# Gated cross-attention, LSTM-like cell and mixture of experts on eight cores: experts with the activations stationary and split weights streamed, and TensorE without its implied waits

## The chip, the cores and the metric

The kernel runs as one program on the 8 cores of one Trainium2 chip. The metric is the device time in microseconds of the slowest core. The kernel before took 296.07 us (median of 3 runs, 295.57 to 296.23).

## What is computed

The reference, cut to what matters here. `x` is (8, 100, 256), the context is (8, 361, 192). The first feed-forward block is a scan over the 8 batches, so its cell state runs through all of them.

```python
x = x + tanh(g_xattn[0]) * xattn0(layernorm(x), ctx)        # 8 heads of 64, context of 361
x = x + tanh(g_ffn[0])   * scan_ffn(layernorm(x))           # c carried from batch to batch
x = x + tanh(g_xattn[1]) * xattn1(ctx, layernorm(x), mask)  # 4 heads, 361 + 100 keys
x = x + tanh(g_ffn[1])   * moe(layernorm(x))

def moe(flat):                                              # 32 experts of width 128, best 4 of 32
    scores = softmax(flat @ router_w.T + router_bias)
    topk_scores, topk_idx = top_k(scores, 4); topk_scores /= topk_scores.sum()
    h = silu(einsum('nd,ehd->neh', flat, gate_w)) * einsum('nd,ehd->neh', flat, up_w)
    expert_out = einsum('neh,edh->ned', h, down_w)
    out = (take(expert_out, topk_idx) * topk_scores).sum(axis=1)
    return out + (silu(flat @ sgate_w.T) * (flat @ sup_w.T)) @ sdown_w.T   # shared expert of 512
```

## The kernel before

Every core computes the first attention and the scan for all 8 batches, since the state runs through them, and keeps its own batch (`choose_x`, `choose_t` on GpSimd, line 393 on). The second attention and the experts it computes for its own batch alone, 100 rows of 256. What is written here of a core holds for all of them.

**Rounds.** The first attention is 32 steps, `p` from 0 to 31, two heads each; four steps (c = 0 to 3) make a round, one round for each batch b, so round 7 is p = 28 to 31. In a step TensorE turns the two heads' probabilities (`turn`, line 504), works off the jobs of `around0(p, 0)`, makes the scores of the next step (`score0`, line 531), the values of this one (`values0`, line 513), and the jobs of `around0(p, 1)`. A job (`beside`, line 584) is a projection of a later batch, a gate of the scan ("gf", "gi", "gc"), the turned inverse sums ("ot"), the output projection ("wo") or, in round 7, the keys of the second attention ("kv"); jobs share PSUM banks in a ring, and ScalarE and VectorE empty them. After p = 31 come the jobs of `AFTER0`: gc(6), kt(0), kt(1), wo(7), kt(2), x1(7) and the three gates of batch 7. I call that the last chain: each of its steps needs the one before. The order on each engine is written out by hand; nothing plans it.

**Matmuls.** The first attention's large products are in fp32r with both operands split in a high and a low part: `product` (line 495) issues high x high, high x low and low x high into one bank, one TensorE instruction each. Transposes are fp32 and take one instruction in the trace. Other matmuls are plain fp32, which the trace shows as two instructions each.

**Experts.** 36 blocks of width 128 (32 experts and 4 of the shared one) are 9 groups of 4, each with 1.5 MB of weights (gate, up, down parts of `PART` columns in one `w_raw` tile). `gate_up(g)` has the weights stationary and the activations `yT` streamed, 100 columns at a time, 16 matmuls for a group, so that the hidden values come out with the width on the partitions, as `down(g)` wants them. ScalarE makes silu (line 1026), VectorE the product with "up" (line 1314). `down(g)` (line 838) makes 100 x 256 for each expert in a bank of its own, and VectorE adds it to `Xo`, weighted by the router (`add_expert`, line 1328). The router's logits come first (line 822), and its softmax and best four run on VectorE and ScalarE beside the first groups.

**Weights.** Group 0 is loaded early. The other eight loads wait on the SP queue until the values of round 7 and wo(7) are done, and the last one until the second attention is done with the tile that it goes to. Each group has a `w_raw` tile of its own.

**Waits.** An instruction of TensorE carries one wait; what more waits a place has go into semaphore instructions ahead of it.

Of the kernel before, what the change touches and what calls it, by code (L numbers as in the profile page):

```python
# [28 lines left out]
EARLY_GROUPS = 2  # L29
BIG = 1e30  # L30
# [48 lines left out]
def build(nc, x, consts_in, ctx, ctx_t, mask, rows, w0, wo0, wffn, wlat, wctx, wo1, wrt, wmoe, ident_in, out):  # L79
# [7 lines left out]
    with ExitStack() as stack, ExitStack() as early, ExitStack() as late:  # L87
# [93 lines left out]
        xnT0 = [sb(n, [128, KD, 2 * S], R, early) for n in ("xnT0H", "xnT0L")]  # L181
        Wo0 = [sb(n, [128, 4, D], R, early) for n in ("Wo0H", "Wo0L")]
        qT0 = [sb(n, [128, 2, 4, 2 * S], R, early) for n in ("qT0H", "qT0L")]
# [5 lines left out]
        w_raw += [sb(f"w_raw{i}", [128, 3 * PART], F, late) for i in range(EARLY_GROUPS, NGROUPS)]  # L189
# [13 lines left out]
        yT = sb("yT", [128, KD, S], F, late)  # L203
# [8 lines left out]
        sil = sb("sil", [128, 2, GROUP * S], F, late)  # L212
        hid = PTs
# [3 lines left out]
        SLOT = [0] + list(range(2, NGROUPS)) + [1]  # L217

        def part(g, p):
# [16 lines left out]
                 "gate_d", "up_d", "sild", "hidd", "downd", "summed"]  # L236
# [6 lines left out]
         logd, lsub, lexp, w_done, gate_d, up_d, sild, hidd, downd, summed) = (sems[n] for n in names)  # L243
# [3 lines left out]
        ld_we = [sem(f"ld_we{g}") for g in range(NGROUPS)]  # L247

# [44 lines left out]
        GATE, UP, DOWN = [bank[4], bank[5]], [bank[6], bank[7]], [bank[0], bank[1], bank[2], bank[3]]  # L293
        SUMS = 1 + NE
# [4 lines left out]
        def _(sp):  # L299
# [9 lines left out]
            def load_group(g):  # L309
                sp.dma_start(w_raw[SLOT[g]][:, :], wmoe[g, :, :]).then_inc(ld_we[g], 16)  # L310

# [42 lines left out]
            sp.wait_ge(summed, SUMS)  # L354
# [128 lines left out]
        def _(pe):  # L483
# [47 lines left out]
            def score0(p):  # L531

                b, c = divmod(p, H0 // 2)
                if c % 2 == 0:
                    emptied(("q", b - b % 2, c // 2))
                emptied(("k", b, c))
                if p:
                    pe.wait_ge(expd, 2 * p)
# [44 lines left out]
            def beside(key):  # L583
# [235 lines left out]
            pe.wait_ge(yt_v, 1)  # L819
            pe.wait_ge(yt_a, 1)  # L820
            for k in range(KD):
                m = pe.matmul(bank[2][0:S, 0:NE], yT[:, k, :], Wrt[:, k, :], start=k == 0, stop=k == KD - 1)
            m.then_inc(logd, 1)

            def gate_up(g):

                pe.wait_ge(ld_we[g], 16)
                for p, (dst, ready, left) in enumerate(((GATE[g % 2], gate_d, sild), (UP[g % 2], up_d, hidd))):
                    w = part(g, p)
                    if g >= 2:  # L830
                        pe.wait_ge(left, g - 1)
                    for e in range(GROUP):
                        for k in range(KD):
                            at = (k * GROUP + e) * 128
                            m = pe.matmul(dst[:, e * S:(e + 1) * S], w[:, at:at + 128], yT[:, k, :], start=k == 0, stop=k == KD - 1)  # L835
                    m.then_inc(ready, 1)

            def down(g):
                w = part(g, 2)
                pe.wait_ge(hidd, g + 1)  # L840
                shared = g == NGROUPS - 1
                for e in range(GROUP):
                    if g and not (shared and e):
                        pe.wait_ge(summed, (g - 1) * GROUP + e + 1)
                    dst = DOWN[0 if shared else e]
                    m = pe.matmul(dst[0:S, 0:D], hid[:, g % 2, e * S:(e + 1) * S], w[:, e * D:(e + 1) * D],  # L846
                                  start=not shared or e == 0, stop=not shared or e == GROUP - 1)
                    if not shared or e == GROUP - 1:
                        m.then_inc(downd, 1)


            pe.wait_ge(pt1_a, 2)
            pe.wait_ge(pt1_v, 2)
            gate_up(0)
            gate_up(1)
            for g in range(NGROUPS):
                down(g)
                if g + 2 < NGROUPS:
                    gate_up(g + 2)

        @block.scalar
        def _(act):
# [156 lines left out]
            copy(yT[:, 1, :], YT[1][:, 0:S]).then_inc(yt_a, 1)  # L1019
            act.wait_ge(lsub, 1)  # L1020
            act.activation(logit[:, :], logit[:, :], ACT.Exp).then_inc(lexp, 1)
            def gated(g):
# [3 lines left out]
                act.activation(sil[:, g % 2, :], GATE[g % 2][:, 0:GROUP * S], ACT.Silu).then_inc(sild, 1)  # L1026

            for g in range(NGROUPS):
                gated(g)

        @block.vector
        def _(dve):
# [130 lines left out]

            dve.wait_ge(ld_x, 32)
# [17 lines left out]
            for p in range(HEADS0 // 2):  # L1182
# [7 lines left out]
                if c == 3:  # L1190
                    sums_inverted(b)
                for key in around0(p, 0):
# [51 lines left out]
                if c == 3 and b + 2 < NB:  # L1244
                    low_ct(b + 2)
            normalise(NB - 1)
            out_low(NB - 1)
            for key in AFTER0:
# [5 lines left out]
                beside(key)  # L1254
            new_cell(NB - 1)

# [49 lines left out]
            dve.tensor_copy(yT[:, 0, :], YT[0][:, 0:S]).then_inc(yt_v, 1)  # L1306

            def hidden(g):
# [3 lines left out]
                if g >= 2:  # L1312
                    dve.wait_ge(downd, (g - 1) * GROUP)
                dve.tensor_tensor(hid[:, g % 2, :], UP[g % 2][:, 0:GROUP * S], sil[:, g % 2, :], ALU.mult).then_inc(hidd, 1)  # L1314

            def add_shared():

                dve.wait_ge(downd, SUMS)
                dve.wait_ge(summed, NE)
                dve.scalar_tensor_tensor(out=Xo[:, :], in0=DOWN[0][0:S, 0:D], scalar=gains[0:S, 3:4], in1=Xo[:, :],  # L1320
                                         op0=ALU.mult, op1=ALU.add).then_inc(summed, 1)

            def add_expert(r):

                dve.wait_ge(downd, r + 1)
                if r:
                    dve.wait_ge(summed, r)
                dve.scalar_tensor_tensor(out=Xo[:, :], in0=DOWN[r % GROUP][0:S, 0:D], scalar=w_tok[:, r:r + 1], in1=Xo[:, :],  # L1328
# [99 lines left out]
```

## Time and profile before

The profiled execution is one run; the page and the rows are of its slowest core, core 4. The span goes from that core's first instruction to its last.

| | us |
|---|---|
| median of 3 runs | 296.07 |
| the profiled execution | 296.54 |
| its span on core 4 | 294.7 |
| spans of the 8 cores | 291.4 to 294.7 |
| TensorE busy | 280.5 (95%) |
| TensorE weight loads busy | 231.3 (78%) |
| VectorE busy | 170.1 (58%) |
| ScalarE busy | 125.9 (43%) |
| GpSimd busy | 53.8 (18%) |

The page says of itself that matmuls are pipelined, so a busy TensorE is not one at its peak: the step from the start of one matmul to that of the next says what one costs in a stream.

### The profile page before, as it was taken

How to read it: one execution, taken by the hardware profiler on the slowest of the kernel's cores; microseconds unless marked ns; L12 is line 12 of the kernel's file. 1: busy time of each engine (PE TensorE's matmuls, PEld its weight loads, DVE VectorE, ACT ScalarE, POOL GpSimd, SP SyncE). 2: the span in 40 equal slices, each digit the busy share in tenths (PEclk: the TensorE clock that was granted, in tenths of full speed). 3: DMA queues.
4: the chain of work that ended last, by engine and by line, in shares of the span. 5: the costliest groups of instructions: out<-in, count | busy, mean ns of one | idle time of the engine just before them, and what ended most of it. 6: DMA issues, size and time to landing. Idle time of an engine off the chain costs nothing.

```text
span 294.7 us, 5872 instructions; the slowest of 8 cores (291.4 to 294.7 us)
## 1 busy us (share of the span) xinstructions
PE 280.5 (95%) x2218; PEld 231.3 (78%) x2218; DVE 170.1 (58%) x413; ACT 125.9 (43%) x347; POOL 53.8 (18%) x73
## 2 busy tenths in 40 slices
PE   6788899999999999999999999999899999999996
PEld 2467678889879888888987988869856649999994
DVE  4576688557776766776656544464432644453543
ACT  1746564554654655465564555445232603001010
POOL 2270603100250400150220040046401100000000
PEclk9999999999999999999999999999995989999999
DMA  6999360010010000000000000000599994000000
GB/s 140 303 277 370 121 242 0 2 50 2 0 53 0 4 28 24 2 1 2 0 3 0 3 0 2 2 0 2 203 364 322 332 335 158 0 2 0 2 0 14
DMA packets 5189, 24.81 MB, mean 84 GB/s; under 512 B 821, under 2 KB 1250, under 8 KB 3882
## 3 DMA queue, kind: packets, MB, share of 16 engines
q1 hardware_dynamic: 5162, 24.44, 25.5%
q8 instruction: 18, 0.29, 0.4%
q14 instruction: 9, 0.07, 0.1%
HBM read 24.34 MB, written 0.10 MB: 83 GB/s over the span
## 4 chain that ended last, share of the span: by engine, by line
PE 79%; DVE 7%; issue 6%; ACT 3%; DMA 2%; POOL 1%; SPq 0%; POOLq 0%; DVEq 0%; ACTq 0%
PE bank L835 11%; PE bank L497 8%; PE bank L580 6%; PE bank L526 6%; PE bank L578 6%; PE bank L545 6%; PE bank L498 6%; PE bank L499 5%; PE bank L846 5%; PE bank L510 5%; DMA cT<-in_ctx_t 2%; PE bank L617 2%; PE bank L616 2%; PE bank L605 2%; PE bank L606 2%
## 5 line engine op out<-in xcount | busy, mean ns | idle before, releaser
L887 ACT ACTIVATE P<-bank,nmax 100x361 f32<-100x361 f32 x64 | 35.5, 560 | 44.8 <-DVE nmax L1091 44.8
L370 POOL TENSOR_TENSOR RS<-MV,nhalf 100x1 f32<-100x1 f32 x18 | 10.2, 568 | 165.8 <-DVE MV L1052 159.6
L1091 DVE TENSOR_REDUCE nmax<-bank 100x1 f32<-100x361 f32 x64 | 31.0, 526 | 5.9 <-PE bank L545 5.8
L835 PEld LDWEIGHTS bank<-yT,w_raw 128*128 128x128 f32 x288 | 33.3, 192 | 0.5
L835 PE MATMUL bank<-yT,w_raw 128*128 128x100 f32 x288 | 33.3, 275 | 0.0
L1097 DVE COPY PTs<-bank 128x300 f32<-128x300 f32 x32 | 14.9, 466 | 24.4 <-PE bank L510 23.1
L1059 DVE TENSOR_TENSOR kT0L<-bank,kT0H 128x362 fp32r<-128x362 f32 x32 | 17.1, 534 | 20.5 <-ACT kT0H L867 20.4
L526 PEld LDWEIGHTS bank<-PTs,v 128*64 128x64 f32 (+1 forms) x384 | 17.7, 136 | 11.1 <-issue 11.0
L526 PE MATMUL bank<-PTs,v 128*64 128x100 f32 (+1 forms) x384 | 23.6, 257 | 2.7 <-DVE PTs L1097 1.4
L580 PE MATMUL bank<-cell,WF 128*128 128x100 f32 x168 | 25.6, 275 | 0.0
L578 PE MATMUL bank<-xT,WF 128*128 128x100 f32 x168 | 25.2, 273 | 0.2 <-DVE cell L1157 0.2
L578 PEld LDWEIGHTS bank<-xT,WF 128*128 128x128 f32 x168 | 23.0, 191 | 0.9 <-issue 0.4
L510 PE MATMUL bank<-ident,P 100*128 100x100 f32 x192 | 22.6, 251 | 1.1 <-ACT P L887 0.9
L580 PEld LDWEIGHTS bank<-cell,WF 128*128 128x128 f32 x168 | 22.1, 192 | 0.0
L510 PEld LDWEIGHTS bank<-ident,P 100*128 100x128 f32 x192 | 18.8, 142 | 2.9 <-ACT P L887 1.9
L1026 ACT ACTIVATE sil<-bank 128x400 f32<-128x400 f32 x9 | 4.5, 504 | 36.1 <-PE bank L835 36.1
L1314 DVE TENSOR_TENSOR PTs<-bank,sil 128x400 f32<-128x400 f32 x9 | 5.2, 575 | 21.0 <-PE bank L835 21.0
L846 PE MATMUL bank<-w_raw,PTs 128*100 128x256 f32 x72 | 16.9, 379 | 0.0
L1328 DVE SCALAR_TENSOR_TENSOR Xo<-bank,w_tok,Xo 100x256 f32<-100x256 f32 x32 | 15.4, 481 | 2.5
L867 ACT ACTIVATE kT0H<-bank 128x362 fp32r<-128x362 f32 x32 | 15.0, 474 | 3.0 <-PE bank L606 3.0
L497 PE MATMUL bank<-cTH,W0H 128*128 128x362 f32 x32 | 13.3, 417 | 1.1 <-DVE W0H L1071 1.1
L867 ACT ACTIVATE PTs<-bank 128x300 f32<-128x300 f32 (+1 forms) x33 | 14.1, 426 | 0.0
(219 smaller groups left out, 602.7 us busy)
## 6 DMA issues: line engine op xcount, KB each, us to landing
w_raw<-in_wmoe SPq DMA_DIRECT2D x9, 1536.0 KB, 15.5
cT<-in_ctx_t SPq DMA_DIRECT2D x8, 362.0 KB, 5.2
WF<-in_wffn SPq DMA_DIRECT2D x1, 2048.0 KB, 15.8
w_raw<-in_w SPq DMA_DIRECT2D x6, 256.0 KB, 7.5
Wlat<-in_wlat SPq DMA_DIRECT2D x1, 768.0 KB, 8.1
X<-in_x SPq DMA_DIRECT2D x1, 600.0 KB
w_raw<-in_wo SPq DMA_DIRECT2D x1, 512.0 KB, 6.3
Wctx<-in_wctx SPq DMA_DIRECT2D x1, 512.0 KB, 7.1
```

Of the source, the lines that this page charges most:

```text
L497: pe.matmul(dst, w[0], v[0], start=start, stop=False)
L498: pe.matmul(dst, w[0], v[1], start=False, stop=False)
L510: m = pe.transpose(bank[4 + g % 2][:, i * S:(i + 1) * S], P[:, g % 3, i * 128:(i + 1) * 128], ident[0:S, 0:S])
L526: m = pe.matmul(bank[7][e * DH:(e + 1) * DH, c * S:(c + 1) * S], v0[0:k, b % 2, i, h * DH:(h + 1) * DH], PTs[0:k, e, i * S:(i + 1) * S], s ...
L545: m = pe.matmul(SBANK[e][0:S, 0:LE], q[i][half], k[j][half], start=n == 0, stop=n == 2)
L578: pe.matmul(part, WF[:, g, k, i * 128:(i + 1) * 128], xT2[:, b % 2, k, :], start=k == 0, stop=False)
L580: m = pe.matmul(part, WF[:, OVER_CELL + g, k, i * 128:(i + 1) * 128], cell2[:, b % 2, k, :], start=False, stop=k == KD - 1)
L835: m = pe.matmul(dst[:, e * S:(e + 1) * S], w[:, at:at + 128], yT[:, k, :], start=k == 0, stop=k == KD - 1)
L846: m = pe.matmul(dst[0:S, 0:D], hid[:, g % 2, e * S:(e + 1) * S], w[:, e * D:(e + 1) * D], start=not shared or e == 0, stop=not shared or e ...
L867: return act.activation(dst, src, ACT.Copy, scale=scale)
L887: act.activation(P[:, g % 3, 0:L], SBANK[g % AHEAD][0:S, 0:L], ACT.Exp, bias=nmax[:, g:g + 1], accum_out=esum[:, g:g + 1]).then_inc(expd, 1)
L1091: dve.tensor_reduce(nmax[:, g:g + 1], SBANK[g % AHEAD][0:S, 0:L], AX.X, ALU.max, negate=True).then_inc(maxed, 1)
```

## The change

1. The experts' gate and up products have the activations stationary (`yT`, now split in high and low, 100 columns) and stream the weights, 512 columns at a time, with `product`: 3 x 2 matmuls for a part, 12 for a group. The weights are split into `wH` (ScalarE, a copy that rounds to fp32r) and `wL` (VectorE, the difference), 5 pairs of tiles used in turn (n = 2g for the gate part of group g, 2g + 1 for its up part).
2. The hidden values now come out with the tokens on the partitions. VectorE multiplies them by silu and by the router's weight (4 operations for a group, 1 for the shared one), TensorE turns them (4 transposes), ScalarE copies them out of PSUM, and `down` adds all 36 blocks up in one bank. The 33 additions on VectorE are replaced by one.
3. Five of the 18 halves are split ahead of the experts: n = 0, 1, 2 in round 7 and n = 3, 4 in the last chain. The other 13 are split in the experts' stage.
4. There are five `w_raw` slots in place of nine. Groups 1 and 2 are loaded once TensorE has done the last keys of round 7 (p = 29), group 3 after kt(2); of groups 5 to 8 the gate and up parts and the down part are loaded apart, each as its place comes free.
5. The logits take both halves of `yT` in fp32: 4 matmuls in place of 2.
6. On TensorE waits are left out that a wait ahead of them already covers.

```diff
@@ the load queue
-            sp.wait_ge(pvd, HEADS0)
-            sp.wait_ge(j1, J1.done(("wo", NB - 1)))
-            for g in range(1, NGROUPS - 1):
+            sp.wait_ge(j1, J1.done(("k", NB - 1, H0 // 2 - 1)))
+            for g in range(1, 3):
                 load_group(g)
             sp.wait_ge(j1, J1.done(("kt", LT - 1)))
+            load_group(3)
             sp.wait_ge(vcd, LT)
-            load_group(NGROUPS - 1)
+            load_group(4)
+            for g in range(5, NGROUPS):
+                sp.wait_ge(w_low, 2 * (g - 5) + 2)
+                sp.dma_start(w_raw[SLOT[g]][:, 0:2 * PART], wmoe[g, :, 0:2 * PART]).then_inc(ld_we[g], 16)
...
@@ TensorE: turn, values0, score0, the keys
                 pe.wait_ge(expd, g + 1)
-                if g >= 2:
-                    pt_wait(g - 2)
...
-                    emptied(("v", b, 1))
                     emptied(("v", b, 2))
-                    if b:
-                        pe.wait_ge(normed, b)
...
-                if p:
-                    pe.wait_ge(expd, 2 * p)
...
-                    pe.wait_ge(ct_split, b + 1)
+                    if c == 0:
+                        pe.wait_ge(ct_split, b + 1)
@@ TensorE: the experts
+            def by_experts(dst, g, p, k):
+                n = (2 * g + p) % HALVES
+                return product(dst[0:S, :], [t[:, k, :] for t in yT], [t[:, k, :] for t in (wH[n], wL[n])], k == 0, k == KD - 1)
...
+            def turn_hidden(g):
+                pe.wait_ge(hidd, g + 1)
...
+                for i in range(GROUP):
+                    m = pe.transpose(HT[g % 2][:, i * S:(i + 1) * S], P[:, g % 2, i * 128:(i + 1) * 128], ident[0:S, 0:S])
...
+            pe.wait_ge(yt_v, 2)
+            pe.wait_ge(w_low, 1)
+            by_experts(GATE[0], 0, 0, 0)
+            pe.wait_ge(yt_v, 3)
+            for k in range(KD):
+                for i, t in enumerate(yT):
+                    m = pe.matmul(bank[2][0:S, 0:NE], t[:, k, :].bitcast(F), Wrt[:, k, :], start=k == i == 0, stop=k == i == 1)
+            m.then_inc(logd, 1)
...
+            for g in range(last - 1):
+                gate(g + 2)
+                turn_hidden(g)
+                up(g + 2)
+                if g + 2 == last:
+                    turn_hidden(g + 1)
                 down(g)
@@ ScalarE
+            def weights_high(n):
+                g, p = divmod(n, 2)
+                act.wait_ge(ld_we[g], 16)
+                if n >= HALVES:
+                    before = n - HALVES
+                    act.wait_ge(up_d if before % 2 else gate_d, before // 2 + 1)
+                copy(wH[n % HALVES][:, :, :], chunks(part(g, p), KD)).then_inc(w_high, 1)
...
+                if p == HEADS0 // 2 - 1:
+                    weights_high(2)
...
+                if b == NB - 1 and c in (1, 2):
+                    weights_high(c - 1)
...
+                if key == ("kt", LT - 1):
+                    weights_high(3)
+                    weights_high(4)
@@ VectorE
+            def weights_low(n):
+                g, p = divmod(n, 2)
+                dve.wait_ge(w_high, n + 1)
+                dve.tensor_tensor(wL[n % HALVES][:, :, :], chunks(part(g, p), KD), wH[n % HALVES][:, :, :].bitcast(F), ALU.subtract).then_inc(w_low, 1)
...
                     sums_inverted(b)
+                    if b == NB - 1:
+                        weights_low(2)
...
+                if b == NB - 1 and c == 2:
+                    weights_low(0)
+                    weights_low(1)
...
+            dve.wait_ge(own_t, NB)
+            weights_low(3)
             new_cell(NB - 1)
+            weights_low(4)
...
+                    for i in range(GROUP):
+                        cols = slice(i * 128, (i + 1) * 128)
+                        m = dve.scalar_tensor_tensor(out=P[:, g % 2, cols], in0=UP[g % 2][0:S, cols], scalar=w_tok[:, g * GROUP + i:g * GROUP + i + 1],
+                                                     in1=sil[0:S, g % 2, cols], op0=ALU.mult, op1=ALU.mult)
```

How the order of VectorE changes in round 7, from the sums of squares of the keys (p = 30) to the low part of the outputs of batch 7 (p = 31). Before:

```order
L1091 TENSOR_REDUCE nmax<-bank 100x1 [waits scored] x2
L1233 TENSOR_REDUCE ssk<-w_raw 128x12 [waits e1a]
L1234 TENSOR_SCALAR ssk<-ssk 128x12 [waits link]
L1097 COPY PTs<-bank 128x300 [waits pvd,ptd]
L1102 RECIPROCAL esum<-esum 100x8 [waits expd]
L1103 COPY spare<-esum 100x512 [waits link]
L1142 TENSOR_TENSOR oT<-bank,spare 128x400 [waits pvd,e1a]
L1147 TENSOR_TENSOR oTl<-oT,oTh 128x400 [waits oth,normed]
```

And now:

```order
L1155 TENSOR_REDUCE nmax<-bank 100x1 [waits scored] x2
L1305 TENSOR_REDUCE ssk<-w_raw 128x12 [waits e1a]
L1306 TENSOR_SCALAR ssk<-ssk 128x12 [waits link]
L1232 TENSOR_TENSOR wL<-w_raw,wH 128x1024 [waits w_high] x2
L1161 COPY PTs<-bank 128x300 [waits pvd,ptd]
L1166 RECIPROCAL esum<-esum 100x8 [waits expd]
L1167 COPY spare<-esum 100x512 [waits link]
L1232 TENSOR_TENSOR wL<-w_raw,wH 128x1024 [waits w_high]
L1206 TENSOR_TENSOR oT<-bank,spare 128x400 [waits pvd,e1a]
L1211 TENSOR_TENSOR oTl<-oT,oTh 128x400 [waits oth,normed]
```

Two low halves stand ahead of the copy `PTs` of the last head, and one ahead of the normalising of batch 7 (`oT`). On ScalarE, over the same stretch (from the second key tile's copy at the end of p = 29 to the copy of the inverse sums), it is now:

```order
L899 ACTIVATE w_raw<-bank 128x256 [waits j1]
L975 ACTIVATE w_raw<-bank 128x256
L899 ACTIVATE wH<-w_raw 128x1024 [waits ld_we0]
L899 ACTIVATE PTs<-bank 128x300 [waits pvd,ptd]
L899 ACTIVATE xT<-bank 128x200 [waits own_t,j1]
L919 ACTIVATE P,esum<-bank,nmax 100x361 [waits ptd,maxed] x2
L963 ACTIVATE gate_fi<-bank,half_bias 128x100 [waits j1]
L963 ACTIVATE gate_fi<-bank,half_bias 128x100
L899 ACTIVATE wH<-w_raw 128x1024 [waits ld_we0]
L899 ACTIVATE PTs<-bank 128x300 [waits pvd,ptd]
L899 ACTIVATE wH<-w_raw 128x1024 [waits ld_we1]
```

Only the three `wH` rows are new. In the experts' stage, TensorE now works off a group like this (the 16 + 4 matmuls of lines 835 and 846 before):

```order
L514 MATMUL bank<-wH,oTh 100x512 [waits sild,w_low]
L515 MATMUL bank<-wL,oTh 100x512
L516 MATMUL bank<-wH,oTl 100x512
...
L856 MATMUL bank<-ident,P 128x100 [waits hidd]
L856 MATMUL bank<-ident,P 128x100 x3
L514 MATMUL bank<-wH,oTh 100x512 [waits hidd,w_low]
L515 MATMUL bank<-wL,oTh 100x512
L516 MATMUL bank<-wH,oTl 100x512
...
L865 MATMUL bank<-w_raw,PTs 100x256 [waits ht_a]
L865 MATMUL bank<-w_raw,PTs 100x256 x3
```

Each triple stands twice (k = 0 and 1). `oTh` and `oTl` are the tiles that now hold the split `yT`.

## Rows read from the trace of the kernel before

**Rows 1.** Windows: busy time by engine, then TensorE's granted clock, DMA share, GB/s
```profile
216.00:243.80 27.80, 25.79 (x127) 14.78 (x125) 12.90 (x37) 7.83 (x21) 3.13 (x4) 0.82 1.00 333
```
**Rows 2.** Chain that ended last: start us, length us, engine and line; fp32r product, then experts
```profile
183.36 0.23 PE bank L498
...
243.84 0.51 PE bank L822 x4
...
253.28 3.55 PE bank L835 x32
256.83 1.73 PE bank L846 x8
...
291.98 0.48 DVE Xo L1320
```
**Rows 3.** Timeline of TensorE in a step of an earlier round: start us, length us
```profile
152.46 0.68 PE L510 MATMUL bank<-ident,P 100*128 100x100 f32 x6
...
152.92 0.41 PE L497 MATMUL bank<-cTH,W0H 128*128 128x362 f32 x1
...
153.17 0.32 PE L498 MATMUL bank<-cTL,W0H 128*128 128x362 f32 x1
...
153.67 0.32 PE L606 MATMUL bank<-cTL,W0H 128*128 128x362 f32 x1
...
153.92 0.41 PE L545 MATMUL bank<-kT0H,qT0H 64*100 64x362 f32 x2
...
154.60 0.74 PE L526 MATMUL bank<-PTs,v 128*64 128x100 f32 x12
```
**Rows 4.** Groups by form: busy us, mean ns of one, idle before
```profile
L870 ACT ACTIVATE W0H<-w_raw 128x1024 fp32r<-128x1024 f32 x1 | 1.1, 1052 | 0.0
L1082 DVE TENSOR_TENSOR cTL<-cT,cTH 128x724 fp32r<-128x724 f32 x6 | 5.4, 906 | 0.1
L1147 DVE TENSOR_TENSOR oTl<-oT,oTh 128x400 fp32r<-128x400 f32 x8 | 4.5, 568 | 0.7 <-ACT oTh L867 0.7
```
**Rows 5.** Timelines of VectorE and GpSimd while the first weights are split
```profile
9.79 0.42 DVE L1071 TENSOR_TENSOR W0H<-w_raw,W0H 64x256 fp32r<-64x256 f32 x1
...
18.48 1.81 POOL L382 TENSOR_TENSOR cTL<-cT,cTH 128x724 fp32r<-128x724 f32 x1
...
18.70 1.87 DVE L1071 TENSOR_TENSOR W0H<-w_raw,W0H 64x256 fp32r<-64x256 f32 x1
```
**Rows 6.** Timeline of round 7, steps p = 29 to 31
```profile
196.80 0.38 ACT L943 ACTIVATE w_raw<-bank 128x256 f32<-128x256 f32 x1
...
198.86 0.66 PE L578 MATMUL bank<-xT,WF 128*128 128x100 f32 x4 [0.21 <-DVE cell L1157]
...
200.81 2.31 POOL L370 TENSOR_TENSOR rk<-ssk,nhalf 128x12 f32<-128x12 f32 x1 [1.27 <-DVE ssk L1234]
200.90 0.58 ACT L931 ACTIVATE gate_fi<-bank,half_bias 128x100 f32<-128x100 f32 x2 [0.51 <-PE bank L580]
...
201.42 0.47 DVE L1097 COPY PTs<-bank 128x300 f32<-128x300 f32 x1 [0.75 <-PE bank L510]
...
203.09 0.74 PE L526 MATMUL bank<-PTs,v 128*64 128x100 f32 x12
203.19 1.76 POOL L467 TENSOR_TENSOR w_raw<-w_raw,rk 128x256 f32<-128x256 f32 x3
```
**Rows 7.** Timeline of the last chain: idle time before, and its releaser, in brackets
```profile
211.65 0.34 ACT L867 ACTIVATE xT<-bank 128x200 f32<-128x200 f32 x1 [2.51 <-PE bank L551]
...
215.63 0.37 DVE L1154 SCALAR_TENSOR_TENSOR kept<-gate_fi,cell 128x200 f32<-128x200 f32 x1 [4.52 <-ACT gate_c L939]
```
**Rows 8.** Loads of expert weights (line 310), and the router's last operation
```profile
DMA to landing us min/median/max: 6.4/15.5/32.1
...
247.62 0.30 DVE L1347 TENSOR_SCALAR w_tok<-logit,lrec,gains 100x32 f32<-100x32 f32 x1
```

More of the change, by code:

```diff
@@ L187, in build, with in_parts @@
         early.close()
-        w_raw += [sb(f"w_raw{i}", [128, 3 * PART], F, late) for i in range(EARLY_GROUPS, NGROUPS)]
+        def in_parts(i):
+            return [sb(f"{n}{i}", [128, KD, GROUP * 128], R, late) for n in ("wH", "wL")]
+        w_parts = [in_parts(0), in_parts(1)]
+        w_raw += [sb(f"w_raw{i}", [128, 3 * PART], F, late) for i in (2, 3)]
+        w_parts += [in_parts(i) for i in range(2, HALVES)]
+        w_raw.append(sb("w_raw4", [128, 3 * PART], F, late))
+        wH, wL = ([pair[i] for pair in w_parts] for i in range(2))
         th = sb("th", [S, D], F, late)
@@ L211, in build @@
         lrec = sb("lrec", [S, 1], F, late)
-        sil = sb("sil", [128, 2, GROUP * S], F, late)
-        hid = PTs
+        sil = spare
+        yT = [t[:, 0, 0:KD, :] for t in (oTh, oTl)]
         late.close()
         bank = [stack.enter_context(nc.psum_tensor(f"bank{i}", [128, 512], F)) for i in range(8)]
-        SLOT = [0] + list(range(2, NGROUPS)) + [1]
+        SLOT = [0, 2, 3, 4, 1, 0, 2, 3, 4]
         def part(g, p):
@@ L247, in build @@
         ld_we = [sem(f"ld_we{g}") for g in range(NGROUPS)]
+        ld_wd = [sem(f"ld_wd{g}") for g in range(5, NGROUPS)]
         def around0(p, place):
@@ new lines, in gate, with up @@
+            def gate(g):
+                pe.wait_ge(w_low, 2 * g + 1)
+                if g >= 2:
+                    pe.wait_ge(sild, g - 1)
+                for k in range(KD):
+                    m = by_experts(GATE[g % 2], g, 0, k)
+                m.then_inc(gate_d, 1)
+            def up(g):
+                pe.wait_ge(w_low, 2 * g + 2)
+                if g >= 2:
+                    pe.wait_ge(hidd, g - 1)
+                for k in range(KD):
+                    m = by_experts(UP[g % 2], g, 1, k)
+                m.then_inc(up_d, 1)
@@ L838, in down @@
+            def turn_hidden(g):
+                pe.wait_ge(hidd, g + 1)
+                if g >= 2:
+                    pe.wait_ge(ht_a, g - 1)
+                for i in range(GROUP):
+                    m = pe.transpose(HT[g % 2][:, i * S:(i + 1) * S], P[:, g % 2, i * 128:(i + 1) * 128], ident[0:S, 0:S])
+                m.then_inc(htd, 1)
             def down(g):
                 w = part(g, 2)
[L840 to L849, printed above, removed]
@@ L852, in _ @@
[L852 to L856, printed above, removed]
+                if g >= 5:
+                    pe.wait_ge(ld_wd[g - 5], 16)
+                pe.wait_ge(ht_a, g + 1)
+                for i in range(GROUP):
+                    m = pe.matmul(TOTAL[0:S, 0:D], PTs[:, g % 2, i * S:(i + 1) * S], w[:, i * D:(i + 1) * D],
+                                  start=g == i == 0, stop=g == NGROUPS - 1 and i == GROUP - 1)
@@ L857, in _ @@
+            gate(1)
+            up(1)
+            last = NGROUPS - 1
+            for g in range(last - 1):
[4 more added lines that the diff above has]
+                    turn_hidden(g + 1)
                 down(g)
-                if g + 2 < NGROUPS:
-                    gate_up(g + 2)
+            turn_hidden(last)
+            down(last - 1)
+            down(last)
         @block.scalar
@@ L1312, in hidden @@
                 if g >= 2:
[L1313 to L1328, printed above, removed]
[L1329 removed]
+                    dve.wait_ge(htd, g - 1)
+                if g == NGROUPS - 1:
+                    m = dve.scalar_tensor_tensor(out=P[:, g % 2, :], in0=UP[g % 2][0:S, :], scalar=gains[0:S, 3:4], in1=sil[0:S, g % 2, :],
+                                                 op0=ALU.mult, op1=ALU.mult)
+                else:
+                    for i in range(GROUP):
+                        cols = slice(i * 128, (i + 1) * 128)
+                        m = dve.scalar_tensor_tensor(out=P[:, g % 2, cols], in0=UP[g % 2][0:S, cols], scalar=w_tok[:, g * GROUP + i:g * GROUP + i + 1],
+                                                     in1=sil[0:S, g % 2, cols], op0=ALU.mult, op1=ALU.mult)
+                m.then_inc(hidd, 1)
             dve.wait_ge(logd, 1)
@@ L1349, in _ @@
             hidden(0)
-            for g in range(NGROUPS):
-                if g + 1 < NGROUPS:
-                    hidden(g + 1)
-                if g == NGROUPS - 1:
-                    add_shared()
-                else:
-                    for r in range(g * GROUP, (g + 1) * GROUP):
-                        add_expert(r)
+            weights_low(5)
+            weights_low(6)
+            for g in range(1, NGROUPS):
+                hidden(g)
+                for n in (2 * g + 5, 2 * g + 6):
+                    if n < 2 * NGROUPS:
+                        weights_low(n)
+            dve.wait_ge(downd, NGROUPS)
+            dve.tensor_tensor(Xo[:, :], TOTAL[0:S, 0:D], Xo[:, :], ALU.add).then_inc(summed, 1)
 def kernel(**inputs):
```

71 lines of the change are left out of this document (41 added, 30 removed).

## The prediction, as put on record before the changed kernel was run

> **What bounds the kernel now.** I read the chain of waits first, then the timeline of the stretches that the change touches, then the groups by form for durations, then the windows. The experts' stage is TensorE alone: in the chain a group is 3.55 us of gate and up matmuls and 1.73 us of down matmuls, back to back, 5.28 us in all, nine times over [rows 2]. The stage from the first logit matmul (243.84) to VectorE's last addition (291.98) takes 48.14 us [rows 2]. So every microsecond that TensorE saves there is one off the time, as long as the others keep up. In round 7 the chain is TensorE again, but with little slack on the helpers: gf(6) at 198.86 waits 0.21 us for the cell [rows 6]. In the last chain ScalarE and VectorE are mostly idle: 2.51 us before the copy `xT`, 4.52 us before `kept` [rows 7].
>
> **The experts' products: a gain.** A streamed fp32r matmul of 512 columns costs 0.23 us in a stream [rows 2]. 12 per group and 9 groups are 108 x 0.23 = 24.8 us. Six transposes take 0.46 us up to the start of what follows [rows 3], 0.08 us each: 36 are 2.9 us. The down matmuls keep form and number, 9 x 1.73 = 15.6 us. The logits double from 4 rows to 8. Their 0.51 us [rows 2] is 0.34 up to the start of the next matmul and the rest fill, so 8 are 0.7. A product that follows fp32 work starts slowly: 152.92 to 153.17 is 0.25 us for 362 columns, where 153.17 to 153.67 has three steps of 0.17 [rows 3]. Some of the 0.08 is hidden in the end of the transposes, so I take 0.05 for each of the 18 changes into fp32r (after the turn and after down), 0.9 us. Bounds: nothing and 0.1 each, 0 to 1.8. Ahead of the stage `yT` needs its low part, one more operation of VectorE that TensorE waits for: by 128x400 at 568 ns and 128x724 at 906 [rows 4] some 0.26 for 100 columns, with its semaphore 0.3 us; the third part is hidden by the first three products. The tail to the last addition stays at 0.2. Sum: 24.8 + 2.9 + 15.6 + 0.7 + 0.9 + 0.3 + 0.2 = 45.4 us against 48.1. **Minus 2.7 us**, between minus 3.6 and minus 1.6.
>
> The Trainium skill, page "TensorE: Matmul & The Clock Gate", section "Back-to-back issue gap", gives N/2.4 + 2.5 ns for one matmul, 216 ns at 512 columns, and 131 ns as a sustained figure. By the first the products would be 23.3 us, by the second 14.1. The row with the same width and type says 230, so I stay with 24.8.
>
> **Can the others keep up?** For a group ScalarE has silu, the copy of the turned values, and two high halves at 1.05 us [rows 4]; taking 0.6 for each of the first two, 3.3 us. VectorE has two low halves: from 400 columns at 568 ns to 724 at 906 it is 1.04 ns a column [rows 4], so 1024 columns are 1.22 us; the four multiplications of 128 columns each are under 0.57, the row of 400. That is under 4.7 us, and nearer 3.6 with 0.3 each. TensorE needs 2.76 + 0.32 + 1.73 + 0.1 = 4.9. Both fit. A half made after turn(g) is wanted a group later. The start is the tight place, since hidden(0) now needs the router's weights. Before, they are ready 4.1 us after the logits started (247.62 + 0.30 against 243.84) [rows 2, 8], of which 3.6 is after the logits. Now the logits end at about 245.7 (0.3 late, 0.7 of products, 0.7 of logits), the weights come at 249.4, hidden(0) is done at 250.7, and the low half 5 at 251.9. TensorE wants hidden(0) after gate(2), at 252.1, and half 5 after the turn, at 252.4. Nothing, with 0.5 us to spare; if it is late, the price is the lateness alone.
>
> **The loads.** Groups 1 and 2 are issued at about 194.2, when the last keys are done. The first load of a burst lands 6.4 us after its issue [rows 8], at 200.6; ScalarE wants group 1 at 203. The later loads run beside work that needs them microseconds later: groups 3 and 4 follow in the last chain and the second attention, and the four late gate-and-up loads of 1 MB have some 20 us of stage. At 333 GB/s [rows 1] 1 MB is 3.1 us. Cost: nothing. If that cover were gone, ScalarE would wait and hold silu behind it.
>
> **Round 7: a cost.** Followed from the rows [rows 6]. High half 0 starts when ScalarE is done with the squares, at 197.2, and ends at 198.2. The copy of the first head's turned values stands behind it and ends at 198.5. So values0(30) starts there, and gf(6) 0.67 later, at 199.2 instead of 198.86: 0.36 late with the semaphore. The tanhs of gf(6) then run from 201.26 (200.90 before) to 201.84, and high half 1 ends at 202.8. VectorE has done low half 0 by then, but low half 1 needs high half 1: 202.85 to 204.05. Behind it stands the copy of the last head's turned values, 0.47 us [rows 6], which was at 201.42 and now ends at 204.5. values0(31), the first to want it, started at 203.09 and now starts at 204.5: **1.4 us late**. The reciprocals, ot, gc(6), the normalising and wo(7) follow in a chain, each 1.4 late. Low half 2 hides behind the wait for the copy of ot. High halves 3 and 4 need 2.1 us and have ScalarE's 2.51; low halves 3 and 4 need 2.4 us, one in VectorE's 4.52 and one in the idle time behind the new cell [rows 7]. Nothing later gives the 1.4 back. Bounds: 0.4, were the low half as fast as nothing but the first delay; 2.8, see the first rival.
>
> **The waits.** About 120 are gone. A second wait is an instruction of the queue ahead of the array, and shows where the array stood still. The second three of the six transposes had two waits and the six run through in 0.46 us; the keys' first product had two as well and starts at once [rows 3]. Ahead of the scores there is a gap, 0.25 us from 153.67 to 153.92 where a step is 0.17. But the values that follow, 154.60, have the same 0.09, and their two waits stay. It is the change of the array's shape, which stays too. I take 0. Were the scores' gap the wait's, 31 x 0.08 = 2.5 us would be gained: the upper bound, and unlikely; below there is nothing, since what is left out was already fulfilled.
>
> **Sum.** 296.54 - 2.7 + 1.4 + 0 = 295.2 by the profiled execution. That lies 0.47 above the median of the runs shown, so I forecast 296.07 - 1.3 = **294.8 us**.
>
> **Rivals.**
> 1. GpSimd shuts VectorE out of the low halves. An operation of VectorE with both inputs in SBUF took 1.87 us in place of 0.42 while GpSimd ran 18.48 to 20.29 [rows 5]. Low half 1 lies beside GpSimd's `rk` and key scaling [rows 6]. If low half 0 holds `rk` back until 201.9, `rk` runs to 204.2 and low half 1 waits for that: it ends at 205.4, and values0(31) is 2.8 late. Against: the scaling, if it starts later than the low half, did not hurt VectorE in the rows. Time: 296.07 - 2.7 + 2.8 = 296.2, no change. The Trainium skill, page "SBUF — State Buffer", section "SBUF: two separate sides", calls that port pair an exclusive lock, held by whichever of the two starts first for its whole instruction. Rows 5 agree with it. Chance 0.13.
> 2. The other side: GpSimd keeps VectorE out for the whole of `rk` and the three scalings, 2.31 + 1.76 us [rows 6]. With `rk` from 201.9 that lasts to 206.0, low half 1 ends at 207.2 and values0(31) starts 4.2 us late: 296.07 - 2.7 + 4.2 = 297.6, slower. It decides for slower from a delay of 3.3 us on. For it: the 1.87 us. Against: between two GpSimd operations VectorE has a gap to slip in. Chance 0.1.
> 3. TensorE's clock. In the second attention the granted clock has a mean of 0.82 over 27.8 us [rows 1]: some 10 us at 1.2 GHz, the lower of its two levels, after work in which TensorE stops for the helpers again and again. The new stall of 1.1 us at 203.4, with the last chain's stops behind it, could bring the lower level there. A third of those 10 us in a stretch of dense matmuls would add half of its length, 1.7 us: 296.5, no change. Chance 0.12.
> 4. The round hides it. If the copy of the last head does not end late (the array gets there later than I think), only 0.4 is left: 296.07 - 2.7 + 0.4 = 293.8. Chance 0.1. That the waits bring something ends in the same place.
> 5. The experts don't gain: helpers late in each group, or slower changes of type. At 5.2 us a group the stage gains 0.4, and the sum is 297.1, slower. Against: 1.2 us of room on VectorE. Chance 0.07.
>
> **How the numbers follow.** My forecast has the remaining chance, 0.48. A measurement of this kernel can tell about 0.2%, 0.6 us. Faster by more than that (under 295.5) are nearly all of the forecast, rival 4, and a part of rival 3 in which the stretch is shorter: 0.44 + 0.1 + 0.06 = 0.6. Within 0.2%: rival 1, half of rival 3, and an edge of the forecast, 0.13 + 0.06 + 0.02 = 0.21. Slower: rivals 2 and 5 and the forecast's other edge, 0.1 + 0.07 + 0.02 = 0.19. The range takes the forecast with its bounds (minus 3.6 with a delay of 0.7 is 293.2; minus 1.6 with 1.4 is 295.9), rivals 1, 3 and 4, and stops at 297.0, short of rival 2 and rival 5: 293.1 to 297.0.
>
> **What would show it.** Products of 100x512 at 0.23 us a step; a group's period of 4.9 us with TensorE's idle time near nothing; values0(31) 1.4 us later than 203.09 with VectorE's copy as releaser and `wL` of 1.22 us before it; the scores' gap of 0.25 unchanged with one wait; `kept` of the last cell at about 217.0 on this core in place of 215.63 [rows 7]. A `wL` of 2 us or more in round 7 would be rivals 1 and 2; a period above 5.1 rival 5; a step of the last chain's matmuls twice as long, rival 3.

## The result, and the profile after

The change takes 295.06 us (median of 8 runs), where the kernel before took 296.47 beside it. The ratio is 0.9957 with a 95% interval of 0.9938 to 0.9976, so 1.3 us are gained, between 0.7 and 1.8, as forecast. A few disturbed executions are left out of every ratio here. The profiled execution took 294.55 us.

The page after: busy time by engine, and TensorE's granted clock in 40 slices.

```profile
span 292.6 us, 5515 instructions; the slowest of 8 cores (288.8 to 292.6 us)
PE 276.9 (95%) x2078; PEld 219.1 (75%) x2078; DVE 180.9 (62%) x425; ACT 147.2 (50%) x374; POOL 55.7 (19%) x73
PEclk9999999999999999999999999999997799999999
```

ScalarE is busy 21.3 us more than before and VectorE 10.8 us more (18 halves each, and on VectorE the 33 additions gone), TensorE 3.6 us less. The spans of three cores after:

```profile
core 1: 288.8 us, clock 1.000
...
core 4: 290.8 us, clock 0.994
core 5: 292.6 us, clock 0.987
```

Core 1 stays at the upper of the two levels, 2.4 GHz, throughout. Core 4 has a short stretch at 1.2 GHz in the second attention and is 2 us longer, core 5 a longer one (223.8 to 230.6) and is 3.8 us longer. The time is that of the slowest core, so part of it is which core has such a stretch, and single times of one kernel differ by more than the 1.3 us in question (294.55 and 295.88 here). I therefore compare stages: the median over the cores of the time from the start of one landmark instruction of the program to the start of the next. `kt(0)` is the first turn of the keys, `kept` the cell's product with the forget gate, `th` the tanh that ScalarE makes at the start of the second attention.

| stage (median of the cores, us) | before | after |
|---|---|---|
| last scores to values0(30) | 0.67 | 1.24 |
| values0(30) to gf(6) | 0.95 | 0.67 |
| gf(6) to values0(31) | 4.23 | 5.37 |
| values0(31) to kt(0) | 2.86 | 3.17 |
| kt(0) to the gates of batch 7 | 2.60 | 2.60 |
| gates to `kept` | 7.08 | 7.08 |
| `kept` to `th` | 2.24 | 2.24 |
| `th` to the last normalising of the second attention, clock undisturbed | 20.45 | 20.45 |
| to the first matmul of the experts | 1.30 | 1.51 |
| first matmul to the last down matmul | 47.73 | 44.22 |
| to the last addition | 0.42 | 0.42 |

From the last scores to the last addition a core with an undisturbed clock takes 88.96 us after and 90.50 before, 1.54 less: round 7 (the first four rows) costs 1.74, and the experts with their start give 3.3.

The chain that ended last, after, core 5: the start of the experts, two groups, and the end.

```profile
245.10 0.47 PE bank L514
245.57 0.24 PE bank L515
246.04 0.65 PE bank L875 x8
...
253.03 0.34 PE bank L856 x4
...
254.77 1.73 PE bank L865 x8
...
257.88 0.34 PE bank L856 x4
...
289.77 0.42 DVE Xo L1433
```

From turn to turn is 4.85 us (253.03 to 257.88), where a group was 5.28 before [rows 2]. The 3.55 us of gate and up there have become 12 products around 0.34 us of transposes, and down's 1.73 stays. The windows view of the same core, in columns like those of [rows 1], has no idle time and no lower clock from there to the end:

```profile
253.03:289.70 36.67, 36.67 (x187) 27.43 (x184) 21.70 (x41) 18.37 (x27) 0.00 (x0) 1.00 0.34 115
```

Round 7 on core 5, the timeline of all engines after, as in [rows 6]:

```profile
197.74 1.06 ACT L899 ACTIVATE wH<-w_raw 128x1024 fp32r<-128x1024 f32 x1
198.68 0.42 ACT L899 ACTIVATE PTs<-bank 128x300 f32<-128x300 f32 x1
199.16 0.74 PE L538 MATMUL bank<-PTs,v 128*64 128x100 f32 x12 [0.50 <-ACT PTs L899]
...
201.14 1.22 DVE L1232 TENSOR_TENSOR wL<-w_raw,wH 128x1024 fp32r<-128x1024 f32 x1
201.37 3.15 POOL L387 TENSOR_TENSOR rk<-ssk,nhalf 128x12 f32<-128x12 f32 x1 [0.39 <-DVE ssk L1306]
201.89 0.58 ACT L963 ACTIVATE gate_fi<-bank,half_bias 128x100 f32<-128x100 f32 x2 [0.94 <-PE bank L590]
202.36 1.06 ACT L899 ACTIVATE wH<-w_raw 128x1024 fp32r<-128x1024 f32 x1
203.45 1.22 DVE L1232 TENSOR_TENSOR wL<-w_raw,wH 128x1024 fp32r<-128x1024 f32 x1 [1.10 <-ACT wH L899]
204.59 0.46 DVE L1161 COPY PTs<-bank 128x300 f32<-128x300 f32 x1
204.59 3.07 POOL L484 TENSOR_TENSOR w_raw<-w_raw,rk 128x256 f32<-128x256 f32 x3
205.20 0.86 DVE L1167 COPY spare<-esum 100x512 f32<-100x512 f32 x1
205.20 0.74 PE L538 MATMUL bank<-PTs,v 128*64 128x100 f32 x12 [1.04 <-DVE PTs L1161]
205.98 1.21 DVE L1232 TENSOR_TENSOR wL<-w_raw,wH 128x1024 fp32r<-128x1024 f32 x1
```

Read it from the last matmul row upwards: values0(31) waits 1.04 us for the copy `PTs`, that copy has no idle time ahead of it, since VectorE is in `wL`, and this `wL` waited 1.10 us for its high half, which ScalarE began at 202.36 behind the two tanhs of gf(6). Two more things differ from [rows 6]. GpSimd's `rk` takes 3.15 us in place of 2.31 and its scaling 3.07 in place of 1.76. And VectorE's copy `spare` takes 0.86 us; in the kernel before it takes 0.43 (row below), with nothing of the scaling beside it.

```profile
202.03 0.43 DVE L1103 COPY spare<-esum 100x512 f32<-100x512 f32 x1
```

### The profile page after: what moved, and what is told of

It reads as the page before. It is cut to its first block, busy times and chain, and to the rows that moved or that the text cites. A ratio compares the mean times of both kernels' runs of the same rounds, so it can differ in the third digit from the quotient of the medians.

```text
span 292.6 us, 5515 instructions; the slowest of 8 cores (288.8 to 292.6 us)
## 1 busy us (share of the span) xinstructions
PE 276.9 (95%) x2078; PEld 219.1 (75%) x2078; DVE 180.9 (62%) x425; ACT 147.2 (50%) x374; POOL 55.7 (19%) x73
## 4 chain that ended last, share of the span: by engine, by line
PE 79%; DVE 9%; issue 7%; ACT 3%; POOL 1%; POOLq 0%; DVEq 0%; ACTq 0%
PE bank L514 11%; PE bank L515 8%; PE bank L516 8%; PE bank L538 6%; PE bank L590 6%; PE bank L588 6%; PE bank L865 5%; PE bank L525 5%; PE bank L555 5%; PE bank L677 3%; DVE v L1183 2%; PE bank L628 2%; PE bank L627 2%; PE bank L616 2%; PE bank L617 2%
## 5 line engine op out<-in xcount | busy, mean ns | idle before, releaser
L1232 DVE TENSOR_TENSOR wL<-w_raw,wH 128x1024 fp32r<-128x1024 f32 x18 | 21.5, 1220 | 11.4 <-ACT wH L899 8.6
L899 ACT ACTIVATE PTs<-bank 128x300 f32<-128x300 f32 (+1 forms) x42 | 18.6, 442 | 2.7 <-PE bank L856 2.7
L899 ACT ACTIVATE wH<-w_raw 128x1024 fp32r<-128x1024 f32 x18 | 18.4, 1058 | 0.0
L514 PE MATMUL bank<-wH,oTh 128*100 128x512 f32 x36 | 15.8, 440 | 0.7 <-DVE oTl L1386 0.7
L865 PEld LDWEIGHTS bank<-w_raw,PTs 128*100 128x100 f32 x72 | 11.8, 166 | 3.5
L516 PE MATMUL bank<-wH,oTl 128*100 128x512 f32 x36 | 14.2, 395 | 0.0
L515 PE MATMUL bank<-wL,oTh 128*100 128x512 f32 x36 | 14.1, 392 | 0.0
```

The lines of the kernel that those rows point to most:

```text
L514: pe.matmul(dst, w[0], v[0], start=start, stop=False)
L515: pe.matmul(dst, w[0], v[1], start=False, stop=False)
L516: return pe.matmul(dst, w[1], v[0], start=False, stop=stop)
L865: m = pe.matmul(TOTAL[0:S, 0:D], PTs[:, g % 2, i * S:(i + 1) * S], w[:, i * D:(i + 1) * D], start=g == i == 0, stop=g == NGROUPS - 1 and i ...
L899: return act.activation(dst, src, ACT.Copy, scale=scale)
L1232: dve.tensor_tensor(wL[n % HALVES][:, :, :], chunks(part(g, p), KD), wH[n % HALVES][:, :, :].bitcast(F), ALU.subtract).then_inc(w_low, 1)
```

## The experiments

My theory: the experts gain what TensorE no longer issues; round 7 costs the stall that low half 1 causes ahead of the copy of the last head; the waits are worth next to nothing. Against it stood that waits cost something at the scores, that GpSimd and VectorE shut each other out, and that the helpers, not TensorE, set the experts' period. What each theory expected of a run is quoted in front of its result.

**The waits by themselves.** The kernel before, with nothing but the waits taken out (the hunk "turn, values0, score0, the keys" of the diff).

> The kernel before with only TensorE's implied waits left out. My theory: 0 to 0.3 us less (ratio 0.999 to 1.000). In the changed kernel's trace the seven values0 steps that open a round (c = 0) came 0.04 to 0.05 us sooner after the one before, all others unchanged; the same seven steps should be shorter here and the gap of 0.25 us ahead of the scores should stay. Rival (the scores' gap is the wait's): the gap falls to 0.17 us and the time by 2.5 us, ratio 0.992.

Measured: 296.31 us beside 296.40, a ratio of 0.9987 (0.9961 to 1.0014). The time alone can't tell this from nothing. The trace can: of the steps from one values0 to the next, those that end where a round opens (rounds 2 to 7) go from 6.704 to 6.658 us or from 6.713 to 6.676, and from round 2 on the others keep their length. All of it lies in one gap, from the last matmul of the scores to the first of the values: 0.48 us before and 0.44 with two of that place's five waits gone, in each of rounds 1 to 7. The gaps ahead of the scores are the same in both kernels to 0.01 us. So about 0.3 us is gained, none of it at the scores.

**The waits put back into the change.**

> The changed kernel with all implied waits put back. My theory: 0.25 us longer than the changed kernel, so a ratio of about 0.9965 to the kernel before; round 7 and the experts' stage as in the changed kernel (values0(31) 7.28 us after the last scores, 44.2 us from the first product to the last down matmul). Rival: the waits carry a larger part of the gain, ratio near 1.000.

```diff
+                if g >= 2:
+                    pt_wait(g - 2)
...
+                    emptied(("v", b, 1))
                     emptied(("v", b, 2))
+                    if b:
+                        pe.wait_ge(normed, b)
...
```

Measured: 296.05 us, a ratio of 0.9984 (0.9953 to 1.0016) to the kernel before. The interval reaches down to what was expected, 0.9965, and up over 1, so it tells nothing of 0.3 us. The stages from the last scores on are those of the change to 0.03 us, and the steps into a new round are back at 6.704 and 6.713 us. The experts and round 7 hold without the waits' part.

**The reciprocals and the copy of the sums ahead of low half 1.** In the change, VectorE.

```diff
                 if c == 3:
-                    sums_inverted(b)
-                    if b == NB - 1:
+                    if b < NB - 1:
+                        sums_inverted(b)
+                    else:
                         weights_low(2)
...
                     weights_low(0)
+                    sums_inverted(b)
                     weights_low(1)
```

> The changed kernel with the reciprocal sums of round 7 (and the copy spare) moved ahead of low half 1, into the 1.1 us in which VectorE waits for high half 1. My theory: the copy spare takes 0.43 us again in place of 0.86, since GpSimd's key scaling no longer runs beside it, ot's turn starts right behind values0(31) (0.67 us) in place of 1.0, and the last chain is 0.3 us sooner. values0(31) itself stays at 7.28 us after the last scores. Rival (GpSimd is not the cause of the 0.86): the copy stays at 0.86 wherever it is.

Measured (one run): 294.65 us. The stall ahead of values0(31) is as in the change (5.38), and the stage behind it is 2.85 in place of 3.17. The timeline of VectorE in that kernel:

```profile
204.64 0.43 DVE L1167 COPY spare<-esum 100x512 f32<-100x512 f32 x1
...
206.73 0.46 DVE L1161 COPY PTs<-bank 128x300 f32<-128x300 f32 x1
```

Away from the key scaling the copy takes 0.43 us again. So 0.31 us of round 7's 1.74 were that copy, with the turning of the sums waiting behind it. The edit changes its place as well as its length, but the place alone would have cost nothing: in the change the copy starts at 205.20, with 0.43 us it would have ended at 205.63, and TensorE's values0(31) runs to about 205.87, as the 0.67 us from values0 to the next job in the table says.

**Half 1 behind the copies.** High half 1 goes behind ScalarE's copy of the last head, low half 1 behind VectorE's.

```diff
                 if p == HEADS0 // 2 - 1:
+                    weights_high(1)
                     weights_high(2)
...
-                if b == NB - 1 and c in (1, 2):
-                    weights_high(c - 1)
+                if b == NB - 1 and c == 1:
+                    weights_high(0)
...
                     if b == NB - 1:
+                        weights_low(1)
                         weights_low(2)
...
                     weights_low(0)
-                    weights_low(1)
```

> The changed kernel with high half 1 behind the first head's copy of turned values and low half 1 behind the last head's copy and the sums; high half 0 and low half 0 where they were. My theory: what delays values0(31) is only that its copies stand behind the halves. It starts 0.5 to 1.1 us sooner (6.2 to 6.8 us after the last scores, from 7.28; low half 0 still stands ahead of the last copy). But two low halves now stand ahead of the normalising, so wo(7) is not much sooner than in the changed kernel. Rival (VectorE's and ScalarE's load as a whole is the limit): values0(31) stays at 7.28.

Measured (one run): 294.54 us. From gf(6) to values0(31) it is 4.26 us, 1.1 less than after the change, and VectorE's copy follows low half 0 at once:

```profile
200.76 1.22 DVE L1233 TENSOR_TENSOR wL<-w_raw,wH 128x1024 fp32r<-128x1024 f32 x1
202.03 0.47 DVE L1162 COPY PTs<-bank 128x300 f32<-128x300 f32 x1
```

values0(31) starts 6.17 us after the last scores, at the near end of what was expected. The stall was half 1 ahead of the copy, as said; its high and its low part were moved together, so the run does not price them apart. The stage behind gives 0.47 back (3.64 for 3.17), in which TensorE waits for the keys that GpSimd scales, and the one behind that is 0.22 shorter.

**Every half in a gap of its engine.** High half 0 goes behind the last exponentials, high half 1 behind the copy of the last head, high half 2 into the last chain; VectorE makes low halves 0 and 1 after the sums are inverted, 2 to 4 in the last chain and behind it.

```diff
+                if p == HEADS0 // 2 - 2:
+                    weights_high(0)
...
+                if key == ("kt", LT - 2):
+                    weights_high(2)
...
                     if b == NB - 1:
-                        weights_low(2)
+                        weights_low(0)
+                        weights_low(1)
...
-                if b == NB - 1 and c == 2:
-                    weights_low(0)
-                    weights_low(1)
...
```

> The changed kernel with each half put into a gap: high half 0 behind the last exponentials, high 1 behind the copy of turned values, high 2 between kt(1) and kt(2), low halves 0 and 1 behind the sums of round 7, low 2 and 3 where 3 and 4 were, low 4 in the 2.9 us in which VectorE waits for the squares of the second attention. My theory (the delay of round 7 is only the order): from the last scores to the last chain's cell matmuls 11.3 to 11.7 us, against 11.3 in the kernel before and 13.05 in the changed one; everything behind unchanged; time 1.3 to 1.7 us under the changed kernel, ratio to the kernel before 0.990 to 0.991. Rival (the work as a whole doesn't fit into the round): 12.5 us or more.

Measured: 292.96 us beside 296.70, a ratio of 0.9874 (0.9851 to 0.9897). This beats both kernels. The stages up to values0(31) are those of the kernel before (0.67, 0.95, 4.23); from the last scores to the gates of batch 7 it is 11.36 us, where before took 11.31 and the change 13.05. An undisturbed core takes 87.21 from the last scores to the last addition, 1.75 less than after the change, where 1.3 to 1.7 were expected; the ratio lies below the expected 0.990 to 0.991 too. Its timeline:

```profile
203.27 2.30 POOL L387 TENSOR_TENSOR rk<-ssk,nhalf 128x12 f32<-128x12 f32 x1 [1.27 <-DVE ssk L1309]
203.88 0.47 DVE L1163 COPY PTs<-bank 128x300 f32<-128x300 f32 x1 [0.75 <-PE bank L525]
204.49 0.43 DVE L1169 COPY spare<-esum 100x512 f32<-100x512 f32 x1
204.83 2.35 DVE L1234 TENSOR_TENSOR wL<-w_raw,wH 128x1024 fp32r<-128x1024 f32 x2
205.55 0.74 PE L538 MATMUL bank<-PTs,v 128*64 128x100 f32 x12
205.65 3.14 POOL L484 TENSOR_TENSOR w_raw<-w_raw,rk 128x256 f32<-128x256 f32 x3
...
208.94 0.63 PE L671 MATMUL bank<-ident,w_raw 128*128 128x128 f32 x4 [0.37 <-POOL w_raw L484]
```

The copy has its 0.75 us of idle time ahead of it as in [rows 6], and values0(31) waits for nothing. What is left of round 7's price is the key scaling: 3.14 us in place of 1.76, and TensorE waits 0.37 us for it. That stage is 0.53 longer than before, and the next one 0.48 shorter (2.12 for 2.60).

**Two products in place of three.**

> The changed kernel without the experts' third product (low part of the activations by high part of the weights), so the computed hidden values lack that term. My theory (TensorE alone sets a group's period of 4.84 us): 4 of 12 matmuls less are 0.93 us, the period falls to 3.9 us unless VectorE, with two low halves of 1.22 and four multiplications, or ScalarE stops it between 3.6 and 3.9. The stage gets 7.5 to 8.4 us shorter. Rival (the helpers already set the period): it stays near 4.8 us.

```diff
-                return product(dst[0:S, :], [t[:, k, :] for t in yT], [t[:, k, :] for t in (wH[n], wL[n])], k == 0, k == KD - 1)
+                pe.matmul(dst[0:S, :], yT[0][:, k, :], wH[n][:, k, :], start=k == 0, stop=False)
+                return pe.matmul(dst[0:S, :], yT[0][:, k, :], wL[n][:, k, :], start=False, stop=k == KD - 1)
```

Measured (one run): 288.96 us. Its chain:

```profile
250.84 0.31 DVE w_tok L1423
251.18 1.13 DVE P L1403 x4
252.31 1.14 DVE wL L1233
253.49 0.48 PE bank L833
...
257.31 0.35 PE bank L857 x4
...
261.28 0.35 PE bank L857 x4
```

The period falls from 4.85 to 3.97 us, by 0.88: four products of 0.2325 are 0.93. So in the change TensorE alone sets the period, and the helpers have room for one of 3.97. Of the gain expected, 7.5 to 8.4 us in the stage, 6.4 came. Most of the missing part is at the start: here the chain runs through the router's weights and low half 5 before TensorE can go on with the up part of group 2, and TensorE waits 0.59 us for the hidden values and 0.57 for low half 5. Ten products fewer stand ahead of that place here, 2.3 us, where the change has only 0.6 us to spare.

**Streaming without the split.** The same order and tiles, but plain fp32 weights and activations, and no halves anywhere.

```diff
-                return product(dst[0:S, :], [t[:, k, :] for t in yT], [t[:, k, :] for t in (wH[n], wL[n])], k == 0, k == KD - 1)
+                return pe.matmul(dst[0:S, :], yF[:, k, :], chunks(part(g, p), KD)[:, k, :], start=k == 0, stop=k == KD - 1)
...
```

> The changed kernel with activations stationary and weights streamed, but in plain fp32, unsplit: no halves, no work of ScalarE and VectorE for them, neither in round 7 nor in the stage. It tells what the split is worth apart from the turned operands. From the down matmuls (256 columns take two rows of 0.216) I expect 0.86 us for 512 columns: 4 x 0.86 + 0.34 + 1.73 = 5.5 us a group against 5.28 before and 4.84 now. Round 7 is as before (values0(31) 5.8 us after the last scores). Stage about 50 us, time 1.5 to 2.5 us above the kernel before, ratio 1.005 to 1.009. Rival (streaming in itself brings the gain): a period of 4.9 us or less.

Measured: 298.76 us, a ratio of 1.0068 (1.0014 to 1.0122). Its chain:

```profile
254.62 0.34 PE bank L856 x4
254.97 1.72 PE bank L834 x4
256.68 1.73 PE bank L865 x8
258.41 1.72 PE bank L834 x4
260.13 0.34 PE bank L856 x4
```

Four instructions of a plain fp32 part take 1.72 us, where six of the split take 1.40. The period is 5.51 us, over the 5.28 of the kernel before, and round 7 is exactly as before (4.23, 2.85, 2.61). So streaming with the turned hidden values is a loss of 0.23 a group, the split turns it into a gain of 0.43, and it is the split alone that costs round 7 anything.

## Why the prediction was right, and where it was not

**Experts, said 2.7, measured 3.3.** The term that was mis-sized is that of the 18 changes into fp32r, "0.05 for each, 0.9 us". The chain of core 5 after, near the end of the stage, has a turn ahead of a product and a turn ahead of `down`, where both are fp32 and nothing changes:

```profile
282.11 0.35 PE bank L856 x4
282.46 0.23 PE bank L514
...
283.86 0.35 PE bank L856 x4
284.21 1.73 PE bank L865 x8
```

The turn takes the same 0.35 us in both, the product behind it 0.23 as in a stream, and `down` 1.73 whether a turn or a product follows. There is no extra time in either place. The 0.08 us for a transpose was a little low: the 0.46 up to the start of what follows ended early, and the slow product behind it, which I took for the price of the change, made that up. The other terms are off by little: products 108 x 0.2325 = 25.1 (24.8 said), transposes 9 x 0.345 = 3.1 (2.9), `down` 15.6, logits 0.65 (0.7), and 0.24 more for the first product, whose 0.47 holds the fill. The sum is 44.7 to the start of the last addition, as 245.10 to 289.77 has it. The start is 0.2 later than before (0.3 said). The lower bound of the term, nothing, was the right value.

The Trainium skill, page "TensorE: Matmul & The Clock Gate", section "Back-to-back issue gap": as estimates from its figures, 108 products at 216 ns are 23.3 us and at 131 ns 14.1. The trace has 0.2325 us a step in this kernel too, so of the two the first is the nearer, 17 ns too small.

**Round 7, said 1.4, measured 1.74.** From the last scores to values0(31) it is 1.43 us more (7.28 for 5.85), in the way said: ScalarE's high half 0 ahead of the copy, the tanhs, high half 1, low half 1, the copy. Half 1 moved behind the copies takes 1.1 us of that away. The other 0.31 was not in the sum: the copy `spare`, with a source and a target in SBUF, beside GpSimd's key scaling. I had looked for that contention at the low halves, which kept their 1.22 us, and not at the short copy between them.

**Waits, said nothing, measured 0.3.** The seven gaps where a round opens are 0.04 to 0.05 us shorter each. I had looked only at one ordinary step. That the gap ahead of the scores is not a wait's has held: it is 0.18 to 0.33 us, by what stands before it, and the same with and without the waits. That it is the change of the array's shape stays an argument; no run changed the shape alone.

**The router's chain, said to have 0.5 us to spare.** By its own terms the logits end at 245.5 and not 245.7, which leaves 0.7. In the change TensorE never waits in the stage. Low half 5 is done at about 252.6 and its first product starts at 253.16 by the timeline, so 0.6 were spare. In the kernel with two products TensorE is there earlier, the 0.6 are gone, and the chain binds.

**The others keep up, the loads cost nothing.** Both as said: TensorE's only idle time in the stage after the change is the 0.65 us ahead of its first product, and a period of 3.97 us could be fed.

**The sum.** The stages give 1.54 us on an undisturbed core, and the 0.3 of the waits lies ahead of that stretch: 1.8 in all. The runs give 1.3, with 0.7 to 1.8. Two errors of 0.6 and 0.3 cancelled in part, and the third was too small to see in the times. The traces' 1.8 is at the edge of what the runs allow, and why the slowest core gained less is open. That 1.3 was forecast and 1.3 measured is so in part luck.

**The rivals.** 1 and 2, GpSimd ahead of VectorE at the low halves: wrong. Low half 0 did push `rk` back, to an end at 204.52, but low half 1 started at 203.45, in the middle of it, and took 1.22 us. It was GpSimd that lost time. The price of rival 2 should have been 4.6 us and not 4.2, as the copy's 0.47 stands behind the half that ends at 207.2. 3, the clock: the stall of 1.0 us and the last chain brought no lower level in any core; each core that has one has it in the second attention or early in the first, at 222 to 231 or 37 to 42 us, in the change and in the kernel with the halves in gaps alike. 4, the round hides it: wrong, 1.43 was seen. 5, no gain in the experts: wrong.

## What to carry to other kernels

When work is prepared ahead of the stage that uses it, what counts is not whether the engine has idle time in sum but what stands right behind each piece in its queue: the same five pairs of halves cost 1.74 us in one order and 0.05 in another. Look for contention at every instruction that lies beside GpSimd, the short ones too, and not only at the new ones. And where a gain comes from streaming in a cheaper form, price the rearrangement and the cheaper form apart: here the first alone loses 0.23 us a group.

## What the runs showed of the hardware

- VectorE and GpSimd hold each other up, and not evenly. `rk`, started 0.23 us into a low half, took 3.15 us for 2.31; the three scalings took 2.74 to 3.14 for 1.76 beside one or two low halves. The low halves took 1.21 to 1.23 us beside either, but the last of the three 1.32 on most cores, and up to 1.46, beside the scalings in the kernels with the sums and with the copies first. The copy `spare` took 0.86 for 0.43 beside the scalings, and 0.43 beside `rk`.
- The Trainium skill, page "SBUF — State Buffer", section "SBUF: two separate sides", has an exclusive lock for the whole instruction of whichever engine starts first. The start of `rk` agrees to 0.15 us: 0.99 us up to the end of the low half and then 2.31 would be 3.30, and 3.15 was measured. Its middle does not: low half 1 and, in the kernel with the halves in gaps, `spare` and a low half ran in full speed while `rk` was under way. `rk` works on 12 columns for 2.3 us; that it uses its inputs only at its start is a guess that no run tested.
- Four plain fp32 instructions of 512 columns take 1.72 us, 0.43 each, against 0.2325 for one in fp32r: three products in fp32r (0.70) are cheaper than one in fp32 (0.86).
- Two waits fewer of five, ahead of the values that open a round, took 0.04 to 0.05 us off a gap of 0.48. Ahead of the other values, with two waits, the gap is as a rule 0.25, and the many other waits that were left out changed no step from round 2 on. What the rest of the 0.44 is made of no run shows.
